# Causal attention block on one core: turned probabilities in nine buffers of two key tiles

**Profiler page.** How to read it: one execution, slowest core, us unless ns; L and a number is a source line. 1 busy time by engine, 2 the same in 40 slices (tenths; PEclk the granted TensorE clock), 3 DMA queues, 4 the chain that set the end, 5 groups by cost and what they waited for, 6 DMA issues and landing times.

```text
span 946.2 us, 25142 instructions
## 1 busy us (share of the span) xinstructions
PE 863.9 (91%) x9993; PEld 541.7 (57%) x9993; DVE 717.7 (76%) x1596; ACT 658.1 (70%) x1849; POOL 428.9 (45%) x704
## 2 busy tenths in 40 slices
PE   7899999999989999999999999999999998989653
PEld 4556576556655565646665566546655665656443
DVE  2887768877787778777688777877688579998874
ACT  2887667876678667777688667776687578886442
POOL 0454634545354634544343534563443437447221
PEclk9999999999999999999999999999999999999875
DMA  2000000000000000000000000000000000000000
GB/s 84 10 2 2 7 1 8 2 2 7 7 3 1 7 2 8 2 1 8 7 2 1 7 7 3 1 7 2 8 2 2 2 4 2 1 1 13 6 18 11
DMA packets 10115, 6.46 MB, mean 7 GB/s; under 512 B 784, under 2 KB 10000, under 8 KB 10000
## 3 DMA queue, kind: packets, MB, share of 16 engines
q1 hardware_dynamic: 10000, 4.85, 1.8%
HBM read 3.75 MB, written 1.05 MB: 5 GB/s over the span
## 4 chain that ended last, share of the span: by engine, by line
PE 77%; DVE 9%; ACT 5%; POOL 5%; issue 3%; DMA 1%; SPq 0%; ACTq 0%; POOLq 0%; DVEq 0%
PE y_ps L991 24%; PE bank L946 23%; PE bank L971 14%; PE bank L916 6%; ACT probs L680 4%; POOL probs L615 3%; PE bank L928 3%; PE bank L1005 3%; DVE negmax L763 2%; DVE turned L756 2%; PE bank L1086 2%; POOL x_lat L628 1%; PE bank L1076 1%; DVE ffn L823 1%; DMA resid<-in_L_attn_x_dram 1%
## 5 line engine op out<-in xcount | busy, mean ns | idle before, releaser
L615 POOL TENSOR_SCALAR probs<-probs,scales 128x512 f32<-128x512 f32 (+3 forms) x640 | 393.8, 644 | 430.3 <-DVE scales L792 384.9
L680 ACT ACTIVATE probs<-bank,negmax 128x512 f32<-128x512 f32 (+3 forms) x640 | 393.3, 628 | 36.6 <-DVE negmax L763 31.8
L763 DVE TENSOR_REDUCE negmax<-bank 128x1 f32<-128x512 f32 (+3 forms) x640 | 353.1, 601 | 44.2 <-PE bank L954 28.4
L946 PE MATMUL bank<-kT,qT 64*128 64x512 f32 (+3 forms) x1280 | 304.4, 559 | 14.4 <-ACT probs L680 5.2
L991 PE MATMUL y_ps<-turned,v 128*64 128x256 f32 (+1 forms) x2304 | 257.0, 371 | 0.7 <-DVE turned L756 0.5
L756 DVE COPY turned<-bank 128x512 f32<-128x512 f32 (+1 forms) x287 | 183.6, 654 | 71.4 <-PE bank L971 70.5
L971 PEld LDWEIGHTS bank<-ident,probs 64*128 64x128 f32 x4352 | 164.7, 139 | 109.2 <-issue 91.8
L654 ACT COPY turned<-bank 128x512 f32<-128x512 f32 (+1 forms) x289 | 158.3, 565 | 92.8 <-PE bank L971 89.9
L991 PEld LDWEIGHTS y_ps<-turned,v 128*64 128x64 f32 x2304 | 158.6, 137 | 99.2 <-issue 30.0
L971 PE MATMUL bank<-ident,probs 64*128 64x64 f32 x4352 | 189.3, 226 | 24.9 <-issue 20.7
L680 ACT ACTIVATION_READ_ACCUMULATOR probs<-bank,negmax 128x1 f32 x640 | 132.6, 207 | 0.0
(11 more groups left out here) (93 smaller groups left out, 529.4 us busy)
## 6 DMA issues: line engine op xcount, KB each, us to landing
resid<-in_L_attn_x_dram SPq DMA_DIRECT2D x2, 512.0 KB, 4.9
out_dram<-ffn SPq DMA_DIRECT2D x8, 128.0 KB, 1.8
w_qp<-in_L_attn_w_q_dram SPq DMA_DIRECT2D x8, 64.0 KB, 2.0
w_kp<-in_L_attn_w_kv_up_dram SPq DMA_DIRECT2D x8, 64.0 KB, 2.8
w_vp<-in_L_attn_w_kv_up_dram SPq DMA_DIRECT2D x8, 64.0 KB, 2.0
w_op<-in_L_attn_w_out_dram SPq DMA_DIRECT2D x8, 64.0 KB, 1.8
ffn<-in_L_ffn_w_down_dram SPq DMA_DIRECT2D x1, 176.0 KB, 3.1
ffn<-in_L_ffn_w_gate_dram SPq DMA_DIRECT2D x1, 128.0 KB, 3.2
```

The source lines that it names most:

```text
L615: pool.tensor_scalar(row, row, scales[:, g, t, h, c:c + 1], 1.0, ALU.mult, ALU.mult).then_inc(rows_scaled, 1)
L680: act.activation(probs_of[g][:, t, h, a:a + m], banks[bank_of(use, h)][:, 0:m], ACT.Exp, bias=negmax[:, g, t, h, c:c + 1], scale=1.0, accu ...
L763: dve.tensor_reduce(negmax[:, g, t, h, c:c + 1], banks[bank_of(use, h)][:, 0:m], AX.X, ALU.max, negate=True).then_inc(max_ready, 1)
L946: ins = pe.matmul(into[h][:, 0:m], qT[rows, i * P:(i + 1) * P], kT[rows, a:a + m], start=True, stop=not end)
```

**Timings so far.**

| what | before |
|---|---|
| median of 3 runs | 953.5 us |
| profiled execution, its own time | 947.98 us |
| span of the profile | 946.2 us |
| PE (TensorE matmul) busy | 863.9 us, 91% |
| DVE (VectorE) busy | 717.7 us, 76% |
| ACT (ScalarE) busy | 658.1 us, 70% |
| POOL (GpSimd) busy | 428.9 us, 45% |
| share of PE in the chain that ended last | 77% |

**Computes.**

```python
def _L0_attn_ref(x, w_kv_down, w_kv_up, w_q, w_out):        # x: (1, 2048, 128), 16 heads of 64
    kv = (x @ w_kv_down) @ w_kv_up
    k, v = (kv[..., :HD], kv[..., HD:])
    ...
    q = (x @ w_q).reshape(Bx, Tx, N_HEAD, HEAD_SIZE)
    att = jnp.einsum('bqhd,bkhd->bhqk', q, k) * scale
    causal = jnp.tril(jnp.ones((Tx, Tx), dtype=bool))
    att = jax.nn.softmax(jnp.where(causal, att, -jnp.inf), axis=-1)
    y = jnp.einsum('bhqk,bkhd->bqhd', att, v)
    return y.reshape(Bx, Tx, HD) @ w_out

def _L0_ffn_ref(x, w_gate, w_up, w_down):                    # both operands of each product in blocks of 16 FP4 values
    h = jax.nn.silu(fp4_linear(x, w_gate)) * fp4_linear(x, w_up)
    return fp4_linear(h, w_down)

x = _layernorm(x + _L0_attn_ref(x, ...))
x = _layernorm(x + _L0_ffn_ref(x, ...))
```

**Change tried.** The three large buffers become nine of two key tiles each (a unit), with the same bytes in all. M is planned, and waits for its copies, unit by unit; a T waits for the M that used its small buffer nine units before. The matmuls of M and T, the copies and their shapes stay as they are; the planned duration of an M is 864 ns, or 650 ns for the last unit of a group, where it was 432 ns for each key tile. The orders of all engines follow from the plan and are made anew.

```diff
-BUFFERS = 3
+UNITS = 9
...
-MAX_RUN = 6
+MAX_RUN = 1
...
-def runs(g):
-
-    out, j, n = [], 0, GT * g + GT
-    while j < n:
-        m = min(MAX_RUN, n - j)
-        if n - j - m == 2 and m == MAX_RUN:
-            m -= 2
-        out.append(list(range(j, j + m)))
-        j += m
-    return out
-
-
-def turns(g, k):
-
-    js = runs(g)[k]
-    return [js[u:u + 2] for u in range(0, len(js), 2)]
+def tiles(u):
+
+    return [2 * u, 2 * u + 1]
+
+
+def units_of(g):
+    return range(g + 1)
+
+
+def starts_run(g, u):
+
+    return u % MAX_RUN == 0
+
+
+def run_of(g, u):
+    return [w for w in units_of(g) if w // MAX_RUN == u // MAX_RUN]
...
-RUN_KEYS = [(p, g, k) for p, g in SEQUENCE for k in range(len(runs(g)))]
-RUN_NUMBER = {key: n for n, key in enumerate(RUN_KEYS)}
+UNIT_KEYS = [(p, g, u) for p, g in SEQUENCE for u in units_of(g)]
+UNIT_NUMBER = {key: n for n, key in enumerate(UNIT_KEYS)}
...
-def run_before(key):
-
-    n = RUN_NUMBER[key] - BUFFERS
-    return RUN_KEYS[n] if n >= 0 else None
+def unit_before(key):
+
+    n = UNIT_NUMBER[key] - UNITS
+    return UNIT_KEYS[n] if n >= 0 else None
...
-            for k in range(len(runs(g))):
-                for u, js in enumerate(turns(g, k)):
-                    after = follow(last_t) + [("scale", p, g, js[-1] // 4)]
-                    if run_before((p, g, k)):
-                        after.append(("M",) + run_before((p, g, k)))
-                    it = (p, g, k, u)
-                    cols = sum(turned_cols(g, j) for j in js)
-                    steps[("T",) + it] = Step(("PE",), 62 * cols / P + 30, after, 2, both("tcopy", *it), "half")
-                    for h in range(2):
-                        steps[("tcopy",) + it + (h,)] = Step(either, 90 + 0.9 * cols / 2, [("T",) + it], 2)
-                    last_t = ("T",) + it
-                after = [c_ for u in range(len(turns(g, k))) for c_ in both("tcopy", p, g, k, u)] + follow(last_m)
-                if k == 0:
-                    after += [c_ for s in halves_used(g) for c_ in both("vcopy", p, s)]
+            for u in units_of(g):
+                after = follow(last_t) + [("scale", p, g, tiles(u)[-1] // 4)]
+                if unit_before((p, g, u)):
+                    after.append(("M",) + unit_before((p, g, u)))
+                it = (p, g, u)
+                cols = sum(turned_cols(g, j) for j in tiles(u))
+                steps[("T",) + it] = Step(("PE",), 62 * cols / P + 30, after, 2, both("tcopy", *it), "half")
+                for h in range(2):
+                    steps[("tcopy",) + it + (h,)] = Step(either, 90 + 0.9 * cols / 2, [("T",) + it], 2)
+                last_t = ("T",) + it
+            for u in units_of(g):
+                after = follow(last_m)
+                if starts_run(g, u):
+                    after += [c_ for w in run_of(g, u) for c_ in both("tcopy", p, g, w)]
+                after += [c_ for s in halves_used(g) for c_ in both("vcopy", p, s)]
+                if u == 0:
                     place = PLACE[(p, g)]
                     if place >= 1:
                         after.append(("ycopy",) + SEQUENCE[place - 1])
                     if place >= 2:
                         after.append(("O",) + SEQUENCE[place - 2])
-                steps[("M", p, g, k)] = Step(("PE",), 432 * len(runs(g)[k]), after, 1, mode="column")
-                last_m = ("M", p, g, k)
+                steps[("M", p, g, u)] = Step(("PE",), 864 if u < g else 650, after, 1, mode="column")
+                last_m = ("M", p, g, u)
...
-        turned = [sb(f"turned{k}", [P, MAX_RUN * 2 * GQ]) for k in range(BUFFERS)]
+        turned = [sb(f"turned{k}", [P, 4 * GQ]) for k in range(UNITS)]
...
-            return turned[RUN_NUMBER[(p, g, k)] % BUFFERS]
+            return turned[UNIT_NUMBER[(p, g, u)] % UNITS]
...
-                _, p, g, k = it
+                _, p, g, u = it
                 place = PLACE[(p, g)]
-                if k == 0:
-                    if place > 0:
-                        pe.wait_ge(y_copied, place)
+                if u == 0 and place > 0:
+                    pe.wait_ge(y_copied, place)
                 for s in halves_used(g):
                     if FIRST_M[(p, s)] == it:
                         wait_in_place(pe, it, [("V", p, s)])
-                wait_in_place(pe, it, [("T", p, g, k, u) for u in range(len(turns(g, k)))])
-                js = runs(g)[k]
-                for j in js:
+                wait_in_place(pe, it, [("T", p, g, u)])
+                for j in tiles(u):
                     lo = 0 if j <= GT * g else P
                     for h in range(2):
-                        a = (j - js[0]) * 2 * GQ + h * (GQ - lo)
+                        a = (j - tiles(u)[0]) * 2 * GQ + h * (GQ - lo)
                         ins = pe.matmul(y_ps[h * HEAD:(h + 1) * HEAD, lo:GQ], v[:, j, h * HEAD:(h + 1) * HEAD],
-                                        turned_of(p, g, k)[:, a:a + GQ - lo],
+                                        turned_of(p, g, u)[:, a:a + GQ - lo],
                                         start=(j == 0), stop=(j == GT * g + GT - 1))
-                if k == len(runs(g)) - 1:
+                if u == units_of(g)[-1]:
```

More of the change, by code:

```diff
@@ L229, in attention_steps @@
                         q, b = group_before(p, g)
-                        k = len(runs(b)) - 1
-                        after.append(("T", q, b, k, len(turns(b, k)) - 1))
+                        after.append(("T", q, b, units_of(b)[-1]))
                     after += [c_ for s in halves_used(g) for w in "qk" for c_ in both("pcopy", p, w, s)]
@@ L349 @@
     for _it in ORDERS[_e]:
-        if _it[0] == "M" and _it[3] != len(runs(_it[2])) - 1:
+        if _it[0] == "M" and _it[3] != units_of(_it[2])[-1]:
             continue
@@ L506, in wait_filled, with turned_of @@
             e.wait_ge(ring_filled, FILL[it])
-        def turned_of(p, g, k):
-            return turned[RUN_NUMBER[(p, g, k)] % BUFFERS]
+        def turned_of(p, g, u):
+            return turned[UNIT_NUMBER[(p, g, u)] % UNITS]
         def copy_out(e, copy, it):
@@ L525, in copy_out @@
             else:
[L526 to L531, removed]
+                _, p, g, u, h = it
+                use = ("T", p, g, u)
+                cols = sum(turned_cols(g, j) for j in tiles(u))
+                to = turned_of(p, g, u)[:, 0:cols].rearrange("p (n r q) -> p n r q", r=2, q=HEAD)
                 wait_filled(e, use)
@@ L725, in body @@
                         b = PLACE[(p, g)] % 2
-                        act.wait_ge(y_filled, count(("M", p, g, len(runs(g)) - 1)))
+                        act.wait_ge(y_filled, count(("M", p, g, units_of(g)[-1])))
                         act.copy(yT[b][:, :], y_ps[:, 0:GQ]).then_inc(y_copied, 1)
@@ L958, in turn @@
             def turn(it):
-                _, p, g, k, u = it
+                _, p, g, u = it
                 wait_free(pe, it)
-                js = turns(g, k)[u]
+                js = tiles(u)
                 pe.wait_ge(rows_scaled, count(("scale", p, g, js[-1] // 4)))
```

**Forecast.** TensorE was taken to set the pace (busy 379.96 of 400 us): 20 to 25 us of 40 us of waits go, less 10 to 17 us for round trips, net gain about 8 us, so 945 us, range 929 to 960.

**Outcome.** New time over old: 0.9717, so faster.

The kernel after takes 926.49 us (median of 4 runs, 923.16 to 927.65), beside 953.45 us before; the ratio is 0.9717, with a 95% interval of 0.9685 to 0.975. The profiled execution of the kernel after is the fastest of its four (the others took 926.4 to 927.7 us), so its stages together are some 3 us shorter than usual.

The account below looks back on a forecast made before the run.

Parts of the forecast that it names:

- The mechanism: Attention part: a turn idle 0.50 us after scores was taken as waiting for a free bank; a product could go there.
- The waits removed: Attention part: of an estimated 40 us of open TensorE waits, 20 to 25 us should go.
- the cost of the added round trips: TensorE, turns to products and back: 160 to 190 stretches of products, 40 to 70 more, costing 10 to 17 us.
- The price of a trip: TensorE: one round trip into value products and back costs about 0.09 + 0.15 = 0.24 us.
- The strongest way to the other side: Turns after every single unit: 168 more round trips cost 40 us, 28 us of waits go, about 966 us; slower had 0.28.
- The small buffers: Turns: each needs one free small buffer instead of a whole large one; no size of its own given.

**Why the prediction was wrong.**

The forecast was 945 us: waits of TensorE filled (20 to 25 us), less the price of more changes between turns and products (10 to 17 us).

The main cause of the gain is the planning of value products by two key tiles: products that are ready earlier run where turns stood waiting for a bank. With that alone, large buffers and old planned durations kept, PE's waits before turns with no visible holder went from 20.7 us (48 times) to 5.1 us (11 times), and the first seven head pairs became 11.6 us shorter; with the full change these waits are 4.1 us (12 times) and the pairs 15.8 us shorter. The other 4 us came with the shorter planned duration of each group's last product (650 ns, before 864). The whole kernel with the units alone took 941.7 us against 950.6 beside it, about 9 of the 27 us: its plan gave everything from the eighth pair on an order that took 215.4 us, where the same kernel planned with 650 ns took 203.0.

- **The mechanism was right.** The forecast took an unexplained 0.50 us before a turn for a wait on a free bank, to be filled by a product. The trace confirms it: the exponential that frees the bank ended 0.10 us before the turn began, and at four more such turns 0.09 to 0.11 us.
- **The waits removed were nearly right.** 20 to 25 of 40 us were expected to go. In the attention part (30 us to the last output projection) PE's idle time went from 43.0 to 24.4 us, so 18.6 us went, 18.2 of them in the first seven pairs.
- **The term that failed is the cost of the added round trips.** 160 to 190 stretches of products were expected where there had been 120 runs, 40 to 70 more, costing 10 to 17 us. PE's busy time in the attention part rose by 1.3 us. Most of the miss is in the number: by the order lists that the kernels make, the stretches with products did rise by 45, from 103 to 148, but the output projections, alone in 24 stretches before, now ride with a product and are alone in 3. So the trips into column mode rose from 128 to 152 only, which is 5.8 us at the forecast's own price. The forecast had counted neither the lone projections nor the runs that already stood together. The rest is that these trips came cheaper: in two head pairs over which both kernels do the same work, six more trips went with 0.8 us more busy time, 0.14 us each; why is not shown.
- **The price of a trip was about right where trips were forced.** It was read as 0.24 us. A version that returns to turns after nearly every unit makes 97 more trips and is 25.4 us slower than the change, 0.26 us each; in the two head pairs of equal work 24 more trips took 7.1 us, 0.30 us each. The strongest way to the other side was a return to turns after every unit, at 966 us; this version comes near to it and took 951.9 us, without loss or gain against before.
- **A term was missing: the eighth pair and what follows.** There the feed-forward work is mixed in, VectorE is busier than TensorE (93.8 against 90.8 us of the 100 from 760 us on), and the plan's order decides. From the start of the eighth pair to the end the profile became 9.1 us shorter (208.8 to 199.7 us), of 24.9 in all; the sum had nothing for it. Some 2.8 us of it are two units that the new plan does earlier, and another execution of the same order, in the changed kernel with large buffers, took 203.0 us. How long this stretch is hangs on the order that the planned durations lead to, which the forecast passed over: with 864 ns in the eighth pair alone it took 214.5 us and the kernel 938.2 instead of 926.5, while 757 or 610 ns there did as well as 650 (926.1 and 927.9 us). The shorter duration without the units gave nothing (956.1 us against 952.0). So it looks like one bad order that is avoided, not a gain that grows with a better number; what is bad in that order stays open.
- **The small buffers do nothing.** The forecast let them share in the gain. Alone they made the kernel 0.5% slower (956.6 us), and with large buffers put back the changed kernel took 927.0 us.

So 18.6 us of waits less 1.3 us of added busy time are 17.3 us in the attention part, where 8 were forecast, and 7.6 us come from the tail behind the last output projection. The border between these two moves with the order (with 757 ns it came 10 us later, in the same time of the whole), so their sum says more than either.

**What to carry to other kernels.**

When a step waits for several copies at once, look for short idle spots of the bounding engine that it could fill, and cut it to the smallest piece that is ready by itself; count the mode changes of the whole engine, lone projections included, before pricing them. When a plan in the kernel is made anew, its last stage can move by as much as the change is worth: compare by stage, see that the stages hold equal work, and take the changed constants of the plan for parts of the change.

**What the runs showed of the hardware.**

Forced round trips of TensorE between products with a 64-row tile and a 64-column tile cost 0.26 us each (25.4 us for 97, over the whole kernel) or 0.30 us (7.1 us for 24, in two head pairs of equal work), though the records hardly show an idle spot: they appear as busy time of PE, 207.82 us against 200.88 in these two pairs. The Trainium skill, in "TensorEngine Tiling (Array Packing)", section "Key Properties", says that a change of tiling mode drains TensorE, without a price. These runs agree in that a change costs time; they do not show that it is a drain.

In some versions TensorE's granted clock fell inside the attention part. In the kernel with units alone this came after PE had been kept waiting: PE was busy 0.88 of the 2.5 us from 777.5 us on, and in the next 2.5 us, fully busy, the granted clock was 0.58, a mix of 2.4 and 1.2 GHz:

```profile
777.50:780.00 2.50, 0.88 (x20) 0.70 (x16) 2.50 (x6) 2.49 (x7) 2.42 (x5) 1.00 0.00 0
780.00:782.50 2.50, 2.50 (x22) 1.60 (x22) 2.05 (x4) 1.96 (x7) 2.50 (x5) 0.58 0.03 7
782.50:785.00 2.50, 2.50 (x18) 1.09 (x16) 1.65 (x4) 1.82 (x6) 1.02 (x2) 0.73 0.00 0
```

Over the whole eighth pair of that kernel the granted clock was 0.98, in the changed kernel 1.00, so by an estimate at most some 3 of its 153.0 us are this. With 610 and 757 ns in the eighth pair the ten microseconds from 811.6 us on were granted 0.86 and 0.89, and those kernels were as fast as the changed one: such falls do not tell the slow order from the others.
